# Attention scores by tiles of 32 array rows instead of block-diagonal keys, with PSUM shared out anew

## What was changed

Two heads are 32 features. The operand that TensorE streams (keys in the softmax stages, queries in l3a) is now written twice by ScalarE as it leaves PSUM, once with the features of the odd heads multiplied by zero and once with those of the even heads. A unit's scores are two matmuls, each of 32 rows of the array (a pair of heads) against 256 columns, into two banks of PSUM. `spread` and its product on GpSimd are gone. The scores now take four banks of PSUM, `ps_o` one instead of two, and `ps_m` one instead of two, and the waits follow from that. VectorE's `normalise` now comes ahead of the unit's own work on the scores instead of behind it.

```diff
-            head_mask = st.sb("head_mask", [P, HEADS])
+            parity = st.sb("parity", [P, 2])
             cols = st.sb("cols", [P, 4])
+            masked = st.sb("masked", [P, 2])
             rows = st.sb("rows", [P, 3, P])
-            xt, qt, kt = (st.sb(n, [P, 2, W]) for n in ("xt", "qt", "kt"))
+            xt, still = (st.sb(n, [P, 2, W]) for n in ("xt", "still"))
+            moving = st.sb("moving", [P, 2, 2, W])
...
-            spread = st.sb("spread", [P, 2, HEADS, P])
...
-            ps_s, ps_o, ps_m = st.ps("ps_s", [P, 2, 512]), st.ps("ps_o", [P, 2, 512]), st.ps("ps_m", [P, 2, 512])
+            ps_s, ps_o, ps_m = st.ps("ps_s", [P, HEADS // 2, 512]), st.ps("ps_o", [P, 512]), st.ps("ps_m", [P, 512])
             ps_p = st.ps("ps_p", [P, 2, 512])
...
+            def score_of(n):
+
+                return ps_s[:, 2 * (n % 2):2 * (n % 2) + 2, 0:2 * P].rearrange("p r (h k) -> p r h k", k=P)
...
-                            pe.wait_ge(sem["k"], c)
+                            pe.wait_ge(sem["v"], c)
                         if self.wo and c >= 3:
-                            pe.wait_ge(sem["ot"], c - 2)
+                            pe.wait_ge(sem["out"], c - 2)
...
                     def project_q(c):
                         pe.wait_ge(sem["xt"], c + 1)
                         if c == 0:
                             pe.wait_ge(sem["w_in"], 16 * loads)
-                        if c >= 1:
-                            pe.wait_ge(sem["v"], c)
-                        if self.wo and c >= 3:
-                            pe.wait_ge(sem["out"], c - 2)
-                        mm(ps_m[:, 1, :], w[self.wq][:, :], xt[:, c % 2, :], start=True, stop=True).then_inc(sem["q_mm"], 1)
+                        mm(ps_m[:, :], w[self.wq][:, :], xt[:, c % 2, :], start=True, stop=True).then_inc(sem["q_mm"], 1)
 
                     def project_k(c):
-                        mm(ps_m[:, 0, :], w[self.wk][:, :], xt[:, c % 2, :], start=True, stop=True).then_inc(sem["k_mm"], 1)
+                        pe.wait_ge(sem["q"], c + 1)
+                        mm(ps_m[:, :], w[self.wk][:, :], xt[:, c % 2, :], start=True, stop=True).then_inc(sem["k_mm"], 1)
 
                     def project_v(c):
-                        pe.wait_ge(sem["q"], c + 1)
+                        pe.wait_ge(sem["k"], c + 1)
...
                     def scores(n):
                         b, half = n // 2, n % 2
-                        pe.wait_ge(sem["spread"], b + 1)
+                        if half == 0:
+                            pe.wait_ge(sem["q"], b // G + 1)
+                            pe.wait_ge(sem["k"], b // G + 1)
                         if n >= 2:
                             pe.wait_ge(sem["score_read"], n - 1)
-                        if half == 0:
-                            pe.wait_ge(sem["q" if softmax else "k"], b // G + 1)
-                        mm(ps_s[:, half, :], stationary[:, b // G % 2, P * (b % G):P * (b % G) + P],
-                           spread[:, b % 2, UNIT * half:UNIT * half + UNIT, :], start=True, stop=True).then_inc(sem["score"], 1)
+                        tokens = slice(P * (b % G), P * (b % G) + P)
+                        for r in range(2 * half, 2 * half + 2):
+                            two = slice(2 * HD * r, 2 * HD * (r + 1))
+                            last = mm(ps_s[:, r, 0:2 * P], still[two, b // G % 2, tokens],
+                                      moving[two, b // G % 2, :, tokens], start=True, stop=True)
+                        last.then_inc(sem["score"], 1)
...
-                        if half == 0 and b >= 2:
-                            pe.wait_ge(sem["o"], b - 1)
+                        if half == 0 and b >= 1:
+                            pe.wait_ge(sem["o"], b)
...
                     def transpose_o(c):
                         pe.wait_ge(sem["o"], G * (c + 1))
-                        pe.wait_ge(sem["k"], min(c + 3, NCH))
-                        if c >= 1:
-                            pe.wait_ge(sem["ot"], c)
-                        for g in range(G):
-                            last = tr(ps_m[:, 0, P * g:P * g + P], o[:, c % 2, g, :], core.ident[:, :])
-                        last.then_inc(sem["o_tr"], 1)
-
-                    def project_out(c):
-                        pe.wait_ge(sem["ot"], c + 1)
                         pe.wait_ge(sem["v"], min(c + 3, NCH))
                         if c >= 1:
                             pe.wait_ge(sem["out"], c)
                         for g in range(G):
-                            last = mm(ps_m[:, 1, P * g:P * g + P], ot[:, c % 2, P * g:P * g + P], w[self.wo][:, :],
+                            last = tr(ps_m[:, P * g:P * g + P], o[:, c % 2, g, :], core.ident[:, :])
+                        last.then_inc(sem["o_tr"], 1)
+
+                    def project_out(c):
+                        pe.wait_ge(sem["ot"], c + 1)
+                        for g in range(G):
+                            last = mm(ps_m[:, P * g:P * g + P], ot[:, c % 2, P * g:P * g + P], w[self.wo][:, :],
...
+                        if what == moved:
+                            if bias and c == 0:
+                                act.wait_ge(sem["masked"], 1)
+                            for half in range(2):
+                                last = nc.scalar.activation(moving[:, c % 2, half, :], ps_m[:, :], ACT.Identity,
+                                                            bias=masked[:, half:half + 1] if bias else 0.0,
+                                                            scale=parity[:, half:half + 1])
+                            last.then_inc(sem[what], 1)
...
-                        if b % G == 0:
-                            pool.wait_ge(sem["k" if softmax else "q"], c + 1)
-                            if self.bo:
-                                pool.wait_ge(sem["x_tr"], c + 1)
-                                nc.gpsimd.tensor_tensor(chunk(core.x, c), chunk(core.x, c),
-                                                        row[self.bo].broadcast_to((P, G, P)), ALU.add).then_inc(sem["bo"], 1)
-                        if b >= 2:
-                            pool.wait_ge(sem["score"], 2 * (b - 1))
-                        one = moving[:, c % 2, P * (b % G):P * (b % G) + P].unsqueeze(1).broadcast_to((P, HEADS, P))
-                        nc.gpsimd.tensor_tensor(spread[:, b % 2, :, :], one,
-                                                head_mask[:, :].unsqueeze(2).broadcast_to((P, HEADS, P)),
-                                                ALU.mult).then_inc(sem["spread"], 1)
...
-                        nc.vector.tensor_reduce(mx[:, n % 2, :], bank4(ps_s[:, n % 2, :]), AX_X, ALU.max).then_inc(sem["max"], 1)
+                        nc.vector.tensor_reduce(mx[:, n % 2, :].rearrange("p (r h) -> p r h", h=2), score_of(n),
+                                                AX_X, ALU.max).then_inc(sem["max"], 1)
...
                     for n in range(NU + lag):
                         c, k = n // (2 * G), n % (2 * G)
+                        m = n - lag
+                        if m >= 0 and m % 2 == 1:
+                            normalise(m // 2)
...
-                        m = n - lag
                         if self.sums and 0 <= n - 3 < NU:
                             sum_weighted(n - 3)
-                        if m >= 0 and m % 2 == 1:
-                            normalise(m // 2)
...
+    put("parity", (np.arange(P)[:, None] // HD % 2 == np.arange(2)[None, :]).astype(np.float32))
```

More of the change, by code:

```diff
@@ L1109, in run @@
             sem = {n: st.sem(n) for n in (
-                "w_in", "x_tr", "xt", "q_mm", "q", "k_mm", "k", "v_mm", "v", "spread", "score", "score_read",
+                "w_in", "x_tr", "xt", "q_mm", "q", "k_mm", "k", "v_mm", "v", "score", "score_read",
                 "max", "exp", "p_tr", "pt", "pv", "rz", "o", "o_tr", "ot", "out_mm", "out", "bo",
-                "g_mm", "gate", "ones", "weighted", "summed")}
+                "g_mm", "gate", "ones", "weighted", "summed", "masked")}
             w = {n: st.sb("w" + str(i), [P, P]) for i, n in enumerate(self.w_names)}
-            head_mask = st.sb("head_mask", [P, HEADS])
+            parity = st.sb("parity", [P, 2])
             cols = st.sb("cols", [P, 4])
+            masked = st.sb("masked", [P, 2])
             rows = st.sb("rows", [P, 3, P])
-            xt, qt, kt = (st.sb(n, [P, 2, W]) for n in ("xt", "qt", "kt"))
+            xt, still = (st.sb(n, [P, 2, W]) for n in ("xt", "still"))
+            moving = st.sb("moving", [P, 2, 2, W])
             v = st.sb("v", [P, 2, G, HEADS, HD + 1])
-            spread = st.sb("spread", [P, 2, HEADS, P])
             pr = st.sb("pr", [P, 2, UNIT, P])
@@ L1138, in run @@
             values = HD + 1 if softmax else HD
-            stationary, moving = (qt, kt) if softmax else (kt, qt)
+            moved = "k" if softmax else "q"
+            moved_bias = self.bk if softmax else self.bq
+            def score_of(n):
```

(60 more changed lines are left out.)

4 lines of the change are left out of this document (2 added, 2 removed).

## The program it belongs to

```python
q = (x @ Wq + bq).reshape(b, s, H, HD)      # H = 8, HD = 16; l0f_att has no biases
k = (x @ Wk + bk).reshape(b, s, H, HD)
v = (x @ Wv + bv).reshape(b, s, H, HD)
scores = jnp.einsum('bqhd,bkhd->bhqk', q, k) / jnp.sqrt(jnp.float32(HD))
attn = jax.nn.softmax(scores, axis=-1)
o = jnp.einsum('bhqk,bkhd->bqhd', attn, v).reshape(b, s, d) @ Wo + bo
...
scores = jnp.einsum('bihd,bjhd->bhij', q, k) / math.sqrt(D)      # l3a
scores = scores * decay[None]
out = jnp.einsum('bhij,bjhd->bihd', scores, v).reshape(B, T, E)
return jax.nn.silu(x @ wg.T + bg) * out
```

## Where the time went without the edit

| | before |
|---|---|
| runs, us | 3892.13, 3909.86, 3897.63 |
| median, us | 3897.63 |
| span of the profiled execution, us | 3891.2 |
| TensorE matmul busy | 2502.3 us (64%) |
| VectorE busy | 2173.5 us (56%) |
| GpSimd busy | 1716.4 us (44%) |
| ScalarE busy | 1038.4 us (27%) |
| stretch of l0f_att | 1266 to 1440 us of the span |
| stretch of l1f_att | 2121 to 2297 us |
| stretch of l2l | 2559 to 2757 us |
| stretch of l3a | 3123 to 3282 us |

### Its profile

How to read it: one execution, slowest core, us unless ns; L and a number is a source line. 1 busy time by engine, 2 the same in 40 slices (tenths; PEclk the granted TensorE clock), 3 DMA queues, 4 the chain that set the end, 5 groups by cost and what they waited for, 6 DMA issues and landing times. The chain is left out here.

```text
span 3891.2 us, 47664 instructions
## 1 busy us (share of the span) xinstructions
PE 2502.3 (64%) x13858; PEld 1923.2 (49%) x13868; DVE 2173.5 (56%) x6097; ACT 1038.4 (27%) x2054; POOL 1716.4 (44%) x1646
## 2 busy tenths in 40 slices
PE   0004888979796981299545982668514388477994
PEld 0002656555564761199323772646413366356993
DVE  8996758586766776011587862267624586400114
ACT  0000221312121540255232532334211111233552
POOL 3552424233343431555333424457456643374552
PEclk9996999989998995599766985889755698798997
DMA  9401000000000000377200003400014410115776
GB/s 127 99 0 42 1 9 0 1 9 1 9 0 5 1 3 11 98 210 214 76 2 6 1 3 95 142 4 1 4 36 133 127 29 2 35 53 179 225 224 168
DMA packets 246261, 231.96 MB, mean 60 GB/s; under 512 B 45337, under 2 KB 212671, under 8 KB 245824
## 3 DMA queue, kind: packets, MB, share of 16 engines
q1 hardware_dynamic: 218496, 187.74, 19.0%
q0 software_dynamic: 23360, 39.95, 3.1%
q10 hardware_dynamic: 4224, 2.10, 0.2%
HBM read 170.96 MB, written 66.81 MB: 61 GB/s over the span
## 5 line engine op out<-in xcount | busy, mean ns | idle before, releaser
L1032 PE MATMUL l0a_ps_a<-l0a_xt,l0a_w 128*128 128x512 f32 x512 | 236.3, 607 | 4.6 <-DVE l0a_mid L923 4.6
L669 PEld LDWEIGHTS l0a_ps_t<-l0a_dft,l0a_spec 128*128 128x128 f32 x1024 | 138.2, 216 | 118.3 <-POOL l0a_spec L798 107.3
L669 PE MATMUL l0a_ps_t<-l0a_dft,l0a_spec 128*128 128x128 f32 x1024 | 150.1, 307 | 71.8 <-POOL l0a_spec L798 71.2
L457 PE MATMUL s4k_ps_t<-ident,s4k_ker 128*128 128x128 f32 x8 | 2.8, 388 | 286.8 <-DVE s4k_ker L429 284.3
L2081 POOL DMA_INDIRECT returned<-l3f_ex_yout,l3f_ex_back x158 | 155.3, 983 | 65.6 <-issue 65.1
L656 PE MATMUL l0a_ps_a<-l_u,l0a_dft 128*128 128x512 f32 (+1 forms) x256 | 132.4, 643 | 65.6 <-DVE l_u L517 65.6
L1853 POOL DMA_INDIRECT slots_in<-l3f_sh_staged,l3f_to x128 | 124.3, 971 | 113.7 <-DVE l3f_sh_staged L1844 77.4
L2012 DVE TENSOR_SCALAR l3f_ex_back<-l3f_ex_xin 128x2 int32<-128x2 f32 x79 | 13.4, 169 | 282.9 <-PE l3f_ex_ps_o L1962 250.5
L729 DVE TENSOR_TENSOR l0a_prods<-l0a_ps_a,s_kf 128x512 f32<-128x512 f32 x256 | 158.9, 683 | 18.5 <-PE l0a_ps_a L656 16.4
L796 POOL TENSOR_TENSOR l0a_spec<-l0a_prods 128x512 f32<-128x512 f32 x64 | 97.2, 1518 | 150.0 <-DVE l0a_prods L729 145.4
L1962 PEld LDWEIGHTS l3f_ex_ps_o<-l3f_ex_weights,l3f_ex_mid 128*128 128x128 f32 x1264 | 153.4, 192 | 4.2
(11 more groups left out here) (648 smaller groups left out, 7412.7 us busy)
## 6 DMA issues: line engine op xcount, KB each, us to landing
l3f_ex_weights<-in_L_ffn_packed_dram SPq DMA_DIRECT2D x79, 514.0 KB
l0f_ex_weights<-in_L_ffn_packed_dram SPq DMA_DIRECT2D x64, 514.0 KB
l1f_ex_weights<-in_L_ffn_packed_dram SPq DMA_DIRECT2D x23, 514.0 KB
slots_in<-zero SPq DMA_DIRECT2D x1, 10191.0 KB, 95.8
l3f_ex_xin<-slots_in SPq DMA_DIRECT2D x79, 129.0 KB
l0f_ex_xin<-slots_in SPq DMA_DIRECT2D x64, 129.0 KB
returned<-zero SPq DMA_DIRECT2D x1, 8192.0 KB, 118.3
l3f_co_y<-returned SPq DMA_DIRECT2D x32, 256.0 KB
```

Source lines behind the costliest of these rows:

```text
L669: last = nc.tensor.matmul(self.ps_y[:, k, P * g:P * g + P], self.spec[:, k, m, g, :], self.dft[:, table, :], start=(m == 0), stop=(m == 1))
L1032: last = nc.tensor.matmul(self.ps_u[:, t, part, :], self.w1[:, col:col + P], self.xt[:, i % 2, :], start=True, stop=True)
```

## A guess before measuring

TensorE was taken to set the pace in l0f_att and l1f_att, VectorE and TensorE to bound l2l, with VectorE's work shortening l3a. Savings of 38 + 20 + 12 = 70 us from 3898 gave 3828 us, range 3785 to 3885.

## On the chip

Change in run time: +6.3%.

| | before | after |
|---|---|---|
| median, us | 3897.24 (4 runs) | 4140.83 (4 runs, 4127.47 to 4163.14) |
| ratio, 95% interval | 1 | 1.063 [1.0592, 1.0668] |
| span of the profiled execution, us | 3891.2 | 4144.1 |
| mean granted clock of TensorE | 0.841 | 0.771 |

What follows compares the result with a forecast made beforehand.

Steps and rivals of the forecast that it cites:

- TensorE at about 2.5 us a unit: l0f_att and l1f_att: with partly overlapping scores, TensorE's time per unit falls from 2.76 us to about 2.5.
- The single bank for outputs and for projections adds waits, so I take 2.45: l0f_att and l1f_att: 2.45 us a unit with waits, saving 0.3 us x 64 units, 19 us in each stage.
- gets shorter without GpSimd beside it: 12 us: l3a: VectorE, busy for 138 of 159 us, gets shorter once GpSimd no longer works beside it, saving 12 us.
- I take off 20 us: l2l: VectorE's wait for GpSimd's products, 11.0 of 40 us, goes with the spreading, saving 20 us.
- I count on 0.8: Scores of a unit in l0f_att and l1f_att: two partly overlapping 32-row passes take 0.8 us instead of 1.08.
- The way to the other side: No overlap, row switching 0.2 us a unit, waits as much: 51 us lost, some 15 won, 3934 us; slower: 0.08.

## Looking back

### Why the prediction was wrong

The prediction was 3828 us, 70 us faster than before; the kernel took 4141, 244 us slower. **The main cause is TensorE's granted clock.** In the four attention stages it fell from about 0.96 to 0.72, 0.75, 0.61 and 0.54, and these stages grew from 753.7 to 1006.0 us, which is the whole difference. TensorE was busy for 240 us more in them, with the same columns to stream, and idle for only 13 us more. Two parts of the change bring the clock down: the 32-row matmuls, worth 143 us, and the rest of the change, above all the single banks with the new order on VectorE, worth the other 109.

**The step that failed: "TensorE at about 2.5 us a unit".** The prediction took TensorE's durations from rows at a clock of 1.00 and shortened those of the scores, as if the clock were a constant of the stage. With 32-row tiles it isn't. Giving the same matmuls all 128 rows (the heads then are no longer kept apart) and changing none of the stages' other instructions cut the stages by 143 us, from 1006.0 to 863.1, and brought the middle of l0f_att back to a clock of 1.00. Putting both matmuls of a unit on the same 32 rows, so that they can't overlap, left TensorE busy for all of 300 us and granted 0.53 to 0.55, and the kernel took 4480 us. In the changed kernel itself the clock fell from 0.90 to 0.50 within 15 us in which TensorE had no gap. So it is the 32-row matmuls that count there, not idle time that the trace shows; the operands come from the same buffers, masked zeros included, in the kernel with 128 rows. Whether it is the few rows at work or the change between 32 and 128 rows twice a unit stays open. One more 128-row matmul a unit, pure extra work, made l0f_att 24 us shorter by raising its clock from 0.72 to 0.96, though the whole kernel took 4182 us. The tiles were tried with the single banks only, never with two banks. The Trainium skill, in "TensorE: Matmul & The Clock Gate" (Part 1), says that the gate goes by how busy TensorE has recently been. The trace agrees for gaps; for the tiles, a busy column at 100% beside a clock of 0.53 shows that this column alone doesn't tell.

**The second miss: "The single bank for outputs and for projections adds waits, so I take 2.45".** These 2.45 us a unit lie even under the 2.5 that the same prediction gave TensorE, so the waits were priced at nothing, and as idle time only. A single bank for the outputs, with the earlier place of the division, put alone into the kernel before, cost 146 us (4036.4 against 3890.2); a single bank for the projections alone cost 70 us (3960.2). All parts but the tiles together cost 146 us too (4040.4 against 3894.3). In the kernel with the single output bank a wait of 2.39 us at a chunk's edge, for VectorE to end a layer norm, was followed by some ten microseconds in which TensorE was busy throughout at the lower level, until the clock came back. The Trainium skill, in "TensorEngine Tiling (Array Packing)" (Gotcha 1), warns that row tiling increases the pressure on PSUM, since different row tiles write to different banks. That agrees: the tiles took four banks for the scores, and the two single banks paid for them.

**l3a: "gets shorter without GpSimd beside it: 12 us".** VectorE's work did get shorter. The groups by line of the kernel before (3130 to 3260 us) and of the changed one (3290 to 3500 us) have these rows for the addition to `h`:

```profile
L1496 DVE TENSOR_TENSOR h<-h,l3a_o 128x128 f32<-128x128 f32 x25 | 26.5, 1059 | 0.9
```

```profile
L1503 DVE TENSOR_TENSOR h<-h,l3a_o 128x128 f32<-128x128 f32 x25 | 7.3, 292 | 0.9
```

It fell from 1059 ns to 292, and VectorE's work in the stage from 138 to 112 us. But that doesn't need the spreading gone: in the kernel with the single output bank and the earlier division, GpSimd still spreads, and the addition takes 292 ns all the same, as it no longer falls beside a product of GpSimd. In the kernel before, it took 1.88 us beside one and 0.29 us with none at its side:

```profile
3210.64 0.29 DVE L1496 TENSOR_TENSOR h<-h,l3a_o 128x128 f32<-128x128 f32 x1
```

```profile
3219.87 1.90 POOL L1399 TENSOR_TENSOR l3a_spread<-l3a_qt,l3a_head_mask 128x1024 f32<-128x1024 f32 x1
3220.04 1.88 DVE L1496 TENSOR_TENSOR h<-h,l3a_o 128x128 f32<-128x128 f32 x1
```

And less work on VectorE did not shorten the stage: TensorE had been busy for 148.9 of the 159 us, more than VectorE with its 138, which the step left out. l3a grew by 112 us. With all 128 rows it still grew by 92, and with the output bank and the earlier division alone by 85.5, so these are its main cause, and the tiles add about 20. The waits for the output bank return there soon after each recovery of the clock, so that the stage spends much of its time at the lower level.

**l2l: "I take off 20 us".** The wait for GpSimd in 40 us did fall from 11.0 to 2.0 us. But that was less the spreading than the slower TensorE, which left GpSimd time to keep up. Over the whole stage the wait was 49.3 us before. Without GpSimd's spreading it was 33.2 with all 128 rows at a clock of 0.91, 15.9 in the changed kernel at 0.61, and 4.7 with both matmuls on the same 32 rows at 0.55; and it was 36.8 in the kernel that changed all but the tiles and kept the spreading. At a clock of 0.61 the stage grew from 209.2 to 263.0 us; with 128 rows it took 210.4, and the 20 us weren't there either.

**The tiles' overlap: "I count on 0.8"** of a unit's 1.08 us of scores, a saving of 0.28. By starts in the timeline, where the clock was full and value products stood ahead, the scores held TensorE for 0.63 us instead of 0.94, a saving of 0.31. The mechanism was right and the size nearly so; the 1.08 us came from lengths that overlap. But where TensorE changed between 32 and 128 rows, its other instructions took longer: the transposes behind the scores 0.50 us instead of 0.43, the value products ahead of them 0.89 instead of 0.82. The kernel with 128 rows in the same instructions has 0.44 and 0.81. So a unit took 2.02 us instead of 2.19, a saving of 0.17, or 11 us for 64 units at full clock. The Trainium skill's "TensorE: Matmul & The Clock Gate" (Part 3) has matmuls on distinct row groups run side by side, and the trace agrees: two thirds of the time for the same columns.

**The way to the other side** named missing overlap, a change of rows that costs 0.2 us a unit, and waits at the same price, and gave 3934 us. The overlap was there. The change of rows cost 0.14 us, near its figure. The waits were right and their price was wrong: it had 26 us for them in l0f_att and l1f_att, and all parts but the tiles cost 52 us there, and some 97 more in l2l and l3a, where it counted on 15 us won. It too left the clock where it was.

Still open: how the cost of the single output bank divides between the bank and the place of the division, whether few rows or the change of rows holds the clock down, what the tiles cost with two banks kept, and why extra 128-row work raised the clock in three stages and not in l3a.

### What to carry to other kernels

Where TensorE is the bound, its clock is a term of the sum. Before a change takes work away from it, opens a gap in its work, or puts it on fewer rows, ask whether the stage still keeps the higher level, and price the other case at twice the duration of all of TensorE's instructions, not only of those that changed. Two buffers of PSUM that seem to have slack can be what hides a neighbour's 3 us task at a chunk's edge; look at the longest thing its reader does, not at its mean. When the busy share stays at 100% and the time grows, read the clock column first. And when a row gets faster, look whether it does so as well in a kernel that keeps the part you took for the cause.

### What the runs showed of the hardware

- With both score matmuls of a unit on the same 32 rows, the granted clock was 0.53 over 160 us in which TensorE was busy for all 160; with 128 rows in the same instructions it was 1.00 over 140 us.
- With the tiles side by side the clock fell from 0.90 to 0.78 and 0.50 in three windows of 5 us with no gap in TensorE's work.
- At full clock the 32-row scores of a unit held TensorE for 0.63 us from their start to the next instruction's, and the 128-row scores with as many columns for 0.86 to 0.94. The 128-row instructions next to the 32-row ones took 0.07 us longer on each side (0.50 instead of 0.43 us, 0.89 instead of 0.82).
- A gap of 2.39 us in TensorE's work was followed by windows at 0.50 and 0.70 with no gap in them; the clock was 1.00 again in the window that began 12 us after the gap's end.
- An extra 128-row matmul a unit made a stage shorter: 239.0 to 214.5 us, at a clock of 0.96 instead of 0.72.
- VectorE's 128 x 128 operations on SBUF took 348 ns instead of a mean of 758 once GpSimd's 1.9 us products no longer ran beside them; a single addition took 1.88 us beside such a product and 0.29 without.
